# Router logits of the second expert layer taken from normalised columns and extra projection columns, and inverse roots computed on VectorE

## The diff under test

The logits of x after attention are split in two: those of x before attention and those of what attention adds. For the first, the normalised columns xn_t of the batch, already on chip, are the stationary operand and the eight gate columns the moving one (pe_row_logits, four tiles in the last block of pairs 0 and 1 of each batch); VectorE multiplies by the root of the variance, which undoes the norm. For the second, w_vo gets eight more columns, its product with the gate, made once in pairs 2 and 3 of the first batch; the projection is 264 columns wide, and VectorE adds the last eight to the logits. The old turning, keeping and turning back are gone, the late logits of the last batch too. The square root of ScalarE and its table are gone from all layer norms: a guess from the bits of the variance and three Newton steps on VectorE take its place. The exp of f1's second half is placed ahead of the tiles and no longer in tile 1.

```diff
-LAST_PAIRS = ((0, 7), (1, 0), (1, 7), (2, 0))
-BACK_BLOCK = (2, 3)
+GATE_PAIRS = 2
+GATED_ROWS = 4
...
-        w_vo = sb("w_vo", [P, PAIRS, D])
+        w_vo = sb("w_vo", [P, PAIRS, D + EXPERTS])
...
+
+        def seed_root(var, root, inv):
+
+            link(nc.vector.tensor_scalar(root.bitcast(I32), var.bitcast(I32), 2, 1, ALU.logical_shift_right,
+                                         ALU.logical_shift_left))
+            link(nc.vector.tensor_scalar(inv.bitcast(I32), root.bitcast(I32), -1.0, float(0x5f375a00), ALU.mult, ALU.add))
 
         def dve_scale(dve, tag, t0, t1, part):
-            total, diff, var, std, inv, shift = (st[:, j, t0:t1] for j in range(6))
-            dve.wait_ge(sem(f"std_{tag}"), part + 1)
-            link(nc.vector.reciprocal(inv, std))
-
-            link(nc.vector.tensor_tensor(diff, inv, inv, ALU.mult))
-            link(nc.vector.tensor_tensor(diff, diff, var, ALU.mult))
-            link(nc.vector.tensor_scalar(diff, diff, -0.5, 1.5, ALU.mult, ALU.add))
-            link(nc.vector.tensor_tensor(inv, inv, diff, ALU.mult))
+            total, diff, var, root, inv, shift = (st[:, j, t0:t1] for j in range(6))
+            seed_root(var, root, inv)
+            for _ in range(3):
+                link(nc.vector.tensor_tensor(diff, inv, inv, ALU.mult))
+                link(nc.vector.scalar_tensor_tensor(diff, diff, -0.5, var, ALU.mult, ALU.mult))
+                link(nc.vector.scalar_tensor_tensor(inv, diff, 1.5, inv, ALU.add, ALU.mult))
+            if tag == "att":
+                nc.vector.tensor_tensor(st[:, 3, t0:t1], var, inv, ALU.mult)
             nc.vector.scalar_tensor_tensor(shift, total, -0.5, inv, ALU.mult, ALU.mult) \
                 .then_inc(sem(f"row_scale_{tag}"), 1)
             dve.wait_ge(sem(f"row_scale_{tag}"), part + 1)
-
-        def act_std(act, tag, t0=0, t1=NT, part=0):
-            act.wait_ge(sem(f"var_{tag}"), part + 1)
-            nc.scalar.activation(st[:, 3, t0:t1], st[:, 1, t0:t1], ACT.Sqrt).then_inc(sem(f"std_{tag}"), 1)
-
-
 
...
         def dve_scale_late(dve, g, t0, t1, part):
             n = t1 - t0
             total, diff = (scratch(SPACE[g][1], 144 + j * AHEAD, n) for j in range(2))
-            var, std, inv, shift = (st[:, j, t0:t1] for j in (1, 3, 4, 5))
-            dve.wait_ge(sem("std_f2"), part + 1)
-            link(nc.vector.reciprocal(inv, std))
-            link(nc.vector.tensor_copy(diff, inv))
-            link(nc.vector.tensor_tensor(diff, diff, inv, ALU.mult))
-            link(nc.vector.tensor_tensor(diff, diff, var, ALU.mult))
-            link(nc.vector.tensor_scalar(diff, diff, -0.5, 1.5, ALU.mult, ALU.add))
-            link(nc.vector.tensor_tensor(inv, diff, inv, ALU.mult))
+            var, root, inv, shift = (st[:, j, t0:t1] for j in (1, 3, 4, 5))
+            seed_root(var, root, inv)
+            for _ in range(3):
+                if g == "a":
+                    link(nc.vector.tensor_copy(diff, inv))
+                link(nc.vector.tensor_tensor(diff, diff if g == "a" else inv, inv, ALU.mult))
+                link(nc.vector.scalar_tensor_tensor(diff, diff, -0.5, var, ALU.mult, ALU.mult))
+                link(nc.vector.scalar_tensor_tensor(inv, diff, 1.5, inv, ALU.add, ALU.mult))
             link(nc.vector.scalar_tensor_tensor(shift, total, -0.5, inv, ALU.mult, ALU.mult))
 
...
-        def pe_pair_turn(pe, n):
...
-        def act_pair_cols(act, n, i):
...
-        def pe_pair_logits(pe, n, i):
...
-        def dve_pair_keep(dve, n, i):
...
-        def pe_back(pe, m, kept):
...
+        def pe_row_logits(pe, b, p):
+
+            for j in range(GATED_ROWS):
+                t = QT * b + GATED_ROWS * p + j
+                for c in range(DC):
+                    last = nc.tensor.matmul(ps_x[:, j * EXPERTS:(j + 1) * EXPERTS], xn_t[:, c, t * P:(t + 1) * P],
+                                            gate_c[:, c, 0:EXPERTS], start=(c == 0), stop=(c == DC - 1))
+            last.then_inc(sem("row_logits"), 1)
+
+        def dve_row_logits(dve, b, p):
+
+            dve.wait_ge(sem("row_logits"), GATE_PAIRS * b + p + 1)
+            t0 = QT * b + GATED_ROWS * p
+            to = logits[:, t0 * EXPERTS:(t0 + GATED_ROWS) * EXPERTS].rearrange("p (t e) -> p t e", e=EXPERTS)
+            sigma = st[:, 3, t0:t0 + GATED_ROWS].unsqueeze(2).to_broadcast([P, GATED_ROWS, EXPERTS])
+            nc.vector.tensor_tensor(to, ps_x[:, 0:GATED_ROWS * EXPERTS].rearrange("p (t e) -> p t e", e=EXPERTS),
+                                    sigma, ALU.mult).then_inc(sem("row_logits_kept"), 1)
+
+        def pe_turn_vo(pe, i):
+
             for j in range(2):
-        def dve_back(dve, m):
...
+                for c in range(DC):
+                    last = nc.tensor.transpose(ps_x[:, (2 * j + c) * P:(2 * j + c + 1) * P],
+                                               w_vo[:, 2 * i + j, c * P:(c + 1) * P], ident[:, :])
+            last.then_inc(sem("vo_turned"), 1)
+
+        def act_vo_columns(act, i):
+            act.wait_ge(sem("vo_turned"), i + 1)
+            nc.scalar.activation(row_pairs[:, i, :], ps_x[:, :], ACT.Copy).then_inc(sem("vo_columns"), 1)
+
+        def pe_gate_vo(pe, i):
+            pe.wait_ge(sem("vo_columns"), i + 1)
+            for j in range(2):
+                for c in range(DC):
+                    last = nc.tensor.matmul(ps_x[:, j * EXPERTS:(j + 1) * EXPERTS],
+                                            row_pairs[:, i, (2 * j + c) * P:(2 * j + c + 1) * P],
+                                            gate_c[:, c, 0:EXPERTS], start=(c == 0), stop=(c == DC - 1))
+            last.then_inc(sem("vo_gated"), 1)
+
+        def act_gate_vo(act, i):
+            act.wait_ge(sem("vo_gated"), i + 1)
+            nc.scalar.activation(w_vo[:, 2 * i:2 * i + 2, D:D + EXPERTS],
+                                 ps_x[:, 0:2 * EXPERTS].rearrange("p (j e) -> p j e", e=EXPERTS),
+                                 ACT.Copy).then_inc(sem("vo_kept"), 1)
 
...
-                if t == 1:
-                    act_exp_top_late(act, "f1b", AHEAD, NT)
...
+            if tag == "f1":
+                act_exp_top_late(act, "f1b", AHEAD, NT)
...
-                    i = pair_at(p, d)
-                    if i is not None:
-
-                        if d == BLOCKS - 1:
-                            shift_copied(2 * g + 2)
-                        logits_kept()
-                        pe_pair_turn(pe, PAIRS * (b - 1) + i)
+                    if d == BLOCKS - 1 and (p < GATE_PAIRS or first_batch):
+                        shift_copied(2 * g + 2)
+                        if p < GATE_PAIRS:
+                            pe_row_logits(pe, b, p)
+                        else:
+                            pe_turn_vo(pe, p - GATE_PAIRS)
 
                 def after_values(p, d):
 
                     g = PAIRS * b + p
-                    if pair_at(p, d) is not None:
-                        pe_pair_logits(pe, PAIRS * (b - 1) + pair_at(p, d), pair_at(p, d))
-                        made[0] = pair_at(p, d) + 1
-                    if last_batch and (p, d) == BACK_BLOCK:
-                        shift_copied(2 * g + 1)
-                        pe_back(pe, b - 1, PAIRS * b)
+                    if d == BLOCKS - 1 and first_batch and p >= GATE_PAIRS:
+                        pe_gate_vo(pe, p - GATE_PAIRS)
...
-                        last = nc.tensor.matmul(ps_m[t % 2][:, 0:D], att_o[:, p, t * P:(t + 1) * P], w_vo[:, p, :],
+                        last = nc.tensor.matmul(ps_m[t % 2][:, 0:D + EXPERTS], att_o[:, p, t * P:(t + 1) * P], w_vo[:, p, :],
                                                 start=(p == 0), stop=(p == PAIRS - 1))
                     last.then_inc(sem("projected"), 1)
-                def late_turn(i):
-
-                    pe.wait_ge(sem("att_added"), QT * b + 2 * i + 2)
-                    bank = ps_s[i // 2][:, i % 2, :]
-                    for c in range(DC):
-                        for j in range(2):
-                            x = x_all[:, b * QT + 2 * i + j, c * P:(c + 1) * P]
-                            last = nc.tensor.transpose(bank[:, (2 * c + j) * P:(2 * c + j + 1) * P], x, ident[:, :])
-                    last.then_inc(sem("late_turned"), 1)
-
                 if last_batch:
                     pe.wait_ge(sem("tile_expert_f2"), 1)
                 for t in range(QT):
-                    if t == 0 and not first_batch and not last_batch:
-                        shift_copied(2 * PAIRS * (b + 1))
-                        pe_back(pe, b - 1, PAIRS * b)
+                    if t == 0 and first_batch:
+                        pe.wait_ge(sem("vo_kept"), PAIRS // 2)
                     if t == 2:
-                        if not first_batch and not last_batch:
-                            pe.wait_ge(sem("logits_back"), b)
-                        elif not last_batch:
+                        if not last_batch:
                             shift_copied(2 * PAIRS * (b + 1))
```

(85 more changed lines are left out.)

18 lines of the change are left out of this document (removed).

## The computation

```python
def ffn(h):                                  # 8 experts, top 1, inner width 128
    logits = h @ gate_w.T                    # 8 logits of a token
    top_v, sel = max(logits), argmax(logits)
    rw = sigmoid(top_v)
    ...                                      # each token: its expert on h * rw
    return u * silu(g) @ w_down[e].T
def attn(h):                                 # 8 heads of 64, a latent of 64 for keys and values
    q, kv = h @ Wq.T, h @ Wkv_down.T
    k, v = kv @ Wk_up.T, kv @ Wv_up.T
    return (softmax(q k' / 8) v) @ Wo.T
x = x + 0.5 * ffn(layernorm(x))
x = x + attn(layernorm(x))
x = x + 0.5 * ffn(layernorm(x))
```

## Where the time went without the edit

| | before |
|---|---|
| median of 3 runs | 1056.22 us (1055.92 to 1057.37) |
| the profiled execution | 1055.38 us, span 1053.5 us |
| granted TensorE clock | 0.971 |
| PE busy | 956.3 us, 91% |
| DVE busy | 704.1 us, 67% |
| ACT busy | 484.4 us, 46% |
| POOL busy | 694.3 us, 66% |

### Its profile

One profiled execution on the slowest core, in us unless ns is written; L12 is line 12 of the kernel. 1 busy time (PEld: TensorE's weight loads), 2 busy tenths in 40 slices (PEclk: granted clock), 3 DMA queues, 4 the chain that ended last, 5 costly groups with the idle time before them and its releaser, 6 DMA issues.

```text
span 1053.5 us, 14843 instructions
## 1 busy us (share of the span) xinstructions
PE 956.3 (91%) x5084; PEld 514.7 (49%) x5084; DVE 704.1 (67%) x1197; ACT 484.4 (46%) x794; POOL 694.3 (66%) x400
## 2 busy tenths in 40 slices
PE   5599966999899999999998999999999999896994
PEld 3388733444443454444446444444544444364883
DVE  5765687477677756766775577676756777766663
ACT  4773332544454354444443544444234444525662
POOL 1345530899899547767870777777457788883775
PEclk9899966999999999999999999999999999998998
DMA  9465521212212100000001000000100030015441
GB/s 333 132 196 151 161 70 65 66 16 72 71 16 76 70 1 1 1 1 1 1 1 70 1 1 1 1 1 1 70 2 1 1 120 1 1 56 168 143 139 54
DMA packets 41688, 61.52 MB, mean 58 GB/s; under 512 B 7114, under 2 KB 35278, under 8 KB 40592
## 3 DMA queue, kind: packets, MB, share of 16 engines
q1 hardware_dynamic: 23616, 31.26, 8.9%
q0 software_dynamic: 9024, 18.69, 6.7%
q10 hardware_dynamic: 8976, 10.63, 2.9%
HBM read 28.28 MB, written 26.64 MB: 52 GB/s over the span
## 4 chain that ended last, share of the span: by engine, by line
PE 64%; DVE 19%; POOL 7%; DMA 3%; issue 3%; ACT 3%; SPq 0%; POOLq 0%; ACTq 0%; DVEq 0%
PE ps_o L1377 15%; PE ps L1364 10%; DVE maxes L1177 9%; PE ps L1171 8%; PE ps L835 7%; DVE rows_store L1749 6%; PE ps_x L1151 5%; POOL arena_b L1853 4%; PE ps_o L853 3%; PE ps L1530 3%; PE ps_x L1399 2%; PE ps L819 2%; DMA x_res<-x_in 1%; POOL sorted_x L1063 1%; PE ps_x L694 1%
## 5 line engine op out<-in xcount | busy, mean ns | idle before, releaser
L1177 DVE TENSOR_REDUCE maxes<-ps 128x2 f32<-128x1024 f32 x256 | 310.7, 1217 | 195.0 <-PE ps L1171 194.2
L1853 POOL TENSOR_TENSOR arena_b<-arena_b 128x1024 f32<-128x1024 f32 x112 | 272.4, 2438 | 171.8 <-PE ps_o L1377 136.5
L1853 POOL TENSOR_TENSOR arena_b<-arena_b,hot_store 128x1024 f32<-128x1024 f32 x108 | 263.6, 2441 | 60.5 <-PE ps_o L1377 28.4
L1364 PE MATMUL ps<-q_split,keys_now 64*128 64x512 f32 x1536 | 205.1, 392 | 0.0
L1618 ACT ACTIVATE arena_b<-ps 128x1024 f32<-128x1024 f32 x144 | 143.2, 1023 | 101.3 <-PE ps L1364 100.2
L1364 PEld LDWEIGHTS ps<-q_split,keys_now 64*128 64x128 f32 x1536 | 145.3, 186 | 32.8 <-issue 4.1
L1377 PE MATMUL ps_o<-arena_b,latent_now 128*64 128x512 f32 x576 | 147.3, 613 | 1.3 <-ACT arena_b L1618 1.3
L1618 ACT ACTIVATE hot_store<-ps 128x1024 f32<-128x1024 f32 x112 | 111.9, 1021 | 57.4 <-PE ps L1364 57.4
L1377 PE MATMUL ps_o<-hot_store,latent_now 128*64 128x512 f32 x448 | 115.1, 610 | 2.6 <-ACT hot_store L1618 2.5
L1749 DVE RECIPROCAL rows_store<-rows_store 128x256 f32<-128x256 f32 (+1 forms) x72 | 112.6, 1565 | 6.5 <-ACT rows_store L1629 6.5
L1171 PE MATMUL ps<-keys_max_now,q_split 64*128 64x512 f32 x384 | 93.8, 485 | 7.3 <-DVE maxes L1177 6.0
(11 more groups left out here) (294 smaller groups left out, 1144.4 us busy)
## 6 DMA issues: line engine op xcount, KB each, us to landing
sorted_y<-arena_b ACTq DMA_DIRECT2D x46, 128.0 KB, 2.3
x_res<-sorted_x SPq DMA_DIRECT2D x32, 130.0 KB, 2.7
x_res<-x_in SPq DMA_DIRECT2D x4, 1024.0 KB, 13.5
scaled_x<-rows_store SPq DMA_DIRECT2D x16, 256.0 KB, 2.7
keys_now<-keys_next SPq DMA_DIRECT2D x4, 1024.0 KB, 4.6
sorted_x<-blank SPq DMA_DIRECT2D x2, 1560.0 KB, 6.3
sorted_x<-blank SPq DMA_DIRECT2D x2, 1430.0 KB, 5.9
arena_a<-w_gu SPq DMA_DIRECT2D x1, 2048.0 KB, 15.5
```

What stands on the lines that cost most here:

```text
L1177: nc.vector.tensor_reduce(maxes[:, 2 * m:2 * m + 2], bank[:, :, :], AX_X, ALU.max) \
L1364: last = nc.tensor.matmul(ps_s[n % 2][:, a, :], keys_now[h, key, k], query[h, p, q], start=False, stop=(kt >= KT - STRIDE and query is q_h ...
L1853: nc.gpsimd.tensor_tensor(t, t, prob(k, kt).rearrange("p a n -> p (a n)"), ALU.add) \
```

## Forecast, written ahead of the run

TensorE was taken to bound the attention batches. Terms -2 (TensorE work and waiting), -1.2, -1.3, -1.2 (tables, exp), +0.8 (scale chain), +0.8 (extra adds) gave -4.1, of which 3.6 was kept: 1052.6 us, range 1048.5 to 1057.

## Measured

The edit cost 0.73% of the run time.

The changed kernel takes 1064.29 us (median of 9 runs, 1060.88 to 1065.99) where the kernel before takes 1056.36 us (10 runs): 7.9 us slower, ratio 1.0073, 95% interval 1.0061 to 1.0084.

The account below looks back on a forecast made before the run.

Parts of the forecast that it names:

- The waiting at the batch ends: At two batch ends, the turning back delays the first projection; removing it gives back 2 us of 4.0 us idle.
- The exp ahead of the tiles: First expert stage: moving the exp ahead spares most of a 2.98 us stall, costs tile 0 some; -1.2 us.
- The longer scale chain: Eleven linked steps of 0.2 us cost 0.8 us at the start of attention, where TensorE waits; hidden elsewhere.
- The price of the logit calls: Eight added calls of 16 eight-column passes, bound by weight loads: 0.11 us a pass, 1.8 us a call, together 14 us.
- the weight columns: Making the projected weight columns costs TensorE 2.6 us once.
- The four transposes of each call taken out: Transposes of x before its logits, about 0.4 us of the 1.4 us removed twelve times.
- A loss through weight loads that don't overlap: Each short pass costs 0.19 us, adding 11.5 us, time about 1064 us; chance of slower overall 0.12.
- The two table loads: Last pair's exponential reload goes, -1.2 us; the 1.28 us load ahead of the second expert stage goes, -1.3 us.

## Review

### Why the prediction was wrong

The forecast was 1052.6 us, 3.6 us faster, with a range up to 1057; the kernel took 1064.29 us, 7.9 us slower than before.

**The main cause: TensorE's clock.** The sum priced every instruction at the duration it had at full clock, and took for granted that the clock stays. This is the step that failed: it put the cost of the clock at nothing. The change does two things that lower it. First, it makes eight calls of 16 matmul passes with only eight moving columns. Of 16 calls in two profiles nine were followed by some 3.4 us at 1.2 GHz, in which eight value passes took 3.15 us instead of 1.99. With 128 moving columns in the same passes none of 24 calls in three profiles was; a call took 2.05 us instead of 1.95, and the kernel went from 1064.84 to 1060.3 us. Second, at the ends of batches 1 and 2 it takes away two small transposes that stood right behind the value passes. TensorE's idle time ahead of the projection is then 1.96 us instead of 1.01, and where the clock fell the first 16 projection passes took 5.49 us instead of 3.69. With 16 transposes, read by nobody, in that idle time, on top of the 128 columns, the ratio to the kernel before fell from 1.004 to 1.001. The two together are 7 of the 8 us (ratio 1.0076 down to 1.001, each to the kernel before on the same chip). In two profiles of the changed kernel the falls between the slow start of attention and the last projection were seven and five, 1.4 to 1.7 us each, where the kernel before had none.

The Trainium skill, "TensorE: Matmul & The Clock Gate", section "What's actually happening", says that a monitor sets the clock's ratio from how busy TensorE has been. The batch ends agree with it in part. Of eight idle gaps of 1.96 to 2.01 us ahead of the projections of batches 1 and 2 seven were followed by a fall, and none of 1.01 to 1.59 us was; but a gap of 1.98 us at the end of batch 0 of the kernel before was not either. Behind the narrow passes the clock fell although the busy row shows 2.00 of 2.00 us, so the busy time of a profile does not foretell the clock.

**What the clock does not explain.** With 128 moving columns and the gaps filled the kernel took 1057.5 us, still 1 us above the kernel before and not 3.6 us below it. So of the 11.5 us by which the forecast missed some 7 are the clock from the batches on, and some 4.6 lie in other terms. The next paragraphs say which ones missed.

**The waiting at the batch ends was said to give back 2 us: it grew.** The step took the turning back of logits for the reason that the projection waited. The wait is for a normalisation that ends 0.55 us or more behind GpSimd's last add, and that add came later: it started level with the last eight value passes before, and 0.85 us behind them in the changed kernel, right after the add before it. The projection's wait for the normalisation rose from 4.0 to 5.0 us in all. With two transposes and VectorE's old wait put back the normalisation took 1.40 us, and the projection still started 0.69 us behind the add. So the work taken off TensorE there was in good part paid back as waiting for GpSimd. For each of batches 1 and 2 the sum had 2.0 us of calls, 0.4 of turning back and 1 of waiting; with no fall in them they became 1.2 and 0.7 us shorter.

The Trainium skill, "SBUF — State Buffer", section "SBUF: two separate sides", says of GpSimd and VectorE that they share a pair of ports as an exclusive lock, which a VectorE instruction with two SBUF inputs needs against a GpSimd instruction that reads SBUF, and that the later one is blocked until the first is over. The trace agrees: this normalisation has two SBUF inputs, and started 1.50 us or 0.41 us into the add it ended 0.55 us behind it both times. Started behind the add it took 0.68 us.

**The exp ahead of the tiles was said to give 1.2 us: nothing of it shows in the time.** ScalarE waited 5.76 us for the logits' maxima, with the tiles' work queued behind that wait, and came to tile 0 at 47.69 us instead of 43.80. Tile 2 then waited 2.68 us at a low clock in one profile and 1.43 at full clock in the other, where it had waited 2.98. Put back into tile 1, the kernel took 1065.37 us against 1064.84. The stage up to attention is 1.6 to 3.5 us longer in the two profiles of the changed kernel. With the roots alone on the kernel before it was 3.2 us longer too, so the exp's place is not needed for that loss, and the longer chain on VectorE has a part in it. So may the clock: its mean over the first 60 us is 0.94 before, 0.86 and 0.91 in the changed kernel, and 0.89 with the roots alone. What share each has was not settled.

**The longer scale chain was priced at 0.8 us and called hidden elsewhere: it was hidden only in part.** Ahead of the first normalised row the price held: from the last step of the variance to that row it is 1.90 us before and 2.69 after. But the chain runs a second time some 22 us later, on a VectorE that takes the maxima TensorE waits for, and there it takes 2.48 us instead of 1.23. The stage from the first row transposes to the first scores is 1.6 to 1.9 us longer, which the sum had not; 1.2 of them are the second chain, which VectorE runs between two pairs of those maxima. The roots alone, which the sum has at 1.7 us of gain (two table loads of 1.2 and 1.3 against 0.8), cost about 1 us, not clear of zero.

**The price of the logit calls held, and the rest of the stage did not follow it.** 1.8 us each was forecast, 1.95 measured (0.12 us a pass), 1.2 us more for the eight. In batch 0 the sum had two calls and the weight columns, 6.2 us in all; it became 2.5 to 3.5 us longer where no fall hit it. The four transposes of each call taken out were priced from the row of their weight loads, 0.42 us; their matmul row shows 0.66. A loss through weight loads that don't overlap (0.19 us a pass, 1064 us) was named as the strongest way to the other side. The time is that one by luck, the mechanism isn't: the passes issued at 0.12 us.

**The two table loads went as forecast.** In the last pair TensorE waits 0.22 us instead of 1.24. Batch 3, where no fall hit it, takes 157.1 us instead of 160.6; the forecast for it was about 3.6 us (four old calls out, two new in, the turning back and one table load). From the last projections to the end 1.0 to 1.3 us were gained, of 1.3 forecast.

What stays open: why some narrow calls are followed by a fall and others not (six of eight in one execution, three in another), why one long gap is followed by a fall and another not, what lowers the clock in the first expert stage, and how the 4.6 us outside the batches' clock divide.

### What to carry to other kernels

A matmul pass with few moving columns costs nearly what one with 128 does here (0.12 against 0.13 us), and it may cost the clock of what comes behind it: look at the granted clock in windows of 1 or 2 us behind each such burst, not at the mean of the span (0.971 against 0.960 here). Padding the moving side to 128 columns was nearly free, and swapping idle time for harmless transposes was worth 3.2 us. Before counting a removed instruction as a gain, ask what it kept apart, and which engine is the next to bind: here two transposes of 0.44 us shortened an idle gap, and behind them stood GpSimd's adds. An engine chain that is hidden in one place has to be looked up at every other place where it runs.

### What the runs showed of the hardware

- Sixteen passes with 128x128 fp32 weights take 1.95 us with 8 moving columns and 2.05 us with 128.
- The clock fell behind calls in which the profile shows TensorE fully busy (2.00 of 2.00 us), for about 3.4 us at 1.2 GHz, 1.7 us of clock lost each time.
- Idle gaps of 1.96 to 2.01 us ahead of the projections of batches 1 and 2 were followed by such a fall in seven of eight cases. With two 0.2 us transposes at the start of the gap, or sixteen in all of it, no fall followed in four cases. Gaps of 1.98 and 1.99 us at the end of batch 0, in the kernel before and with the roots alone, were not followed by one either.
- An elementwise multiply of VectorE with two operands in SBUF, started beside an add of GpSimd, ended 0.55 us behind it whether it began 0.4 or 1.5 us after it.
